# Layer 2's key softmax: maximum and difference taken by VectorE from the bank

**Profiler page.** One profiled execution on the slowest core, in us unless ns is written; L12 is line 12 of the kernel. 1 busy time (PEld: TensorE's weight loads), 2 busy tenths in 40 slices (PEclk: granted clock), 3 DMA queues, 4 the chain that ended last, 5 costly groups with the idle time before them and its releaser, 6 DMA issues.

```text
span 138.8 us, 3171 instructions; the slowest of 8 cores (136.1 to 138.8 us)
## 1 busy us (share of the span) xinstructions
PE 108.9 (78%) x1268; PEld 86.5 (62%) x1268; DVE 98.7 (71%) x243; ACT 60.8 (44%) x128; POOL 42.2 (30%) x58
## 2 busy tenths in 40 slices
PE   0896951499999799846797899887899799977550
PEld 0994641378886677633684686765788698856440
DVE  0279299745989959999777969965894428378783
ACT  3920441291167757321125628521524843593530
POOL 6000021792000000335725326062007653224430
PEclk9999996558999999999599999999999999999999
DMA  4999999983980000000000000000000000001003
GB/s 116 231 305 323 290 293 222 378 322 107 208 161 0 0 5 0 0 7 0 0 0 0 0 0 2 5 0 0 2 0 5 5 0 0 5 0 43 5 0 113
DMA packets 4622, 10.94 MB, mean 79 GB/s; under 512 B 472, under 2 KB 3416, under 8 KB 4064
## 3 DMA queue, kind: packets, MB, share of 16 engines
q1 hardware_dynamic: 4048, 10.37, 26.6%
q10 hardware_dynamic: 560, 0.38, 0.9%
HBM read 10.20 MB, written 0.55 MB: 77 GB/s over the span
## 4 chain that ended last, share of the span: by engine, by line
PE 53%; DVE 21%; ACT 9%; issue 6%; POOL 5%; DMA 2%; DVEq 0%; POOLq 0%; ACTq 0%
PE bank L525 17%; PE bank L534 7%; PE bank L778 3%; PE bank L645 3%; PE bank L569 3%; PE bank L579 3%; PE bank L613 2%; PE bank L660 2%; DMA x<-in_x 2%; PE bank L541 2%; ACT q1t L412 2%; PE bank L684 2%; PE bank L672 2%; ACT vbd L505 2%; PE bank L794 2%
## 5 line engine op out<-in xcount | busy, mean ns | idle before, releaser
L525 PE MATMUL bank<-ht,w 128*128 128x256 f32 x48 | 14.7, 474 | 1.2 <-ACT ht L451 1.1
L525 PEld LDWEIGHTS bank<-ht,w 128*128 128x128 f32 x48 | 11.3, 243 | 4.0 <-ACT ht L451 1.3
L525 PE MATMUL bank<-orow,w 128*128 128x80 f32 (+1 forms) x64 | 11.5, 330 | 0.7 <-ACT orow L491 0.7
L534 PE MATMUL bank<-w,ht 128*128 128x256 f32 x48 | 11.4, 383 | 0.0
L525 PEld LDWEIGHTS bank<-orow,w 128*128 128x128 f32 x64 | 9.5, 191 | 1.7 <-ACT orow L491 0.9
L330 POOL TENSOR_TENSOR x<-h,sample_rows 128x512 f32<-128x512 f32 x2 | 2.5, 1261 | 25.4 <-DVE h L1020 25.4
L534 PEld LDWEIGHTS bank<-w,ht 128*128 128x128 f32 x48 | 9.0, 191 | 1.4 <-ACT ht L488 0.2
L363 POOL TENSOR_TENSOR z<-z,max 128x320 f32<-128x320 f32 x8 | 5.8, 728 | 11.4 <-DVE max L1155 11.4
L515 ACT ACTIVATE probt<-bank 128x512 f32<-128x512 f32 x8 | 4.7, 597 | 7.6 <-PE bank L807 7.4
L995 DVE SCALAR_TENSOR_TENSOR kbd<-bank,small 128x512 f32<-128x512 f32 x8 | 5.5, 744 | 3.2 <-PE bank L525 3.2
L1151 DVE TENSOR_TENSOR z<-bank,tmask 128x160 f32<-128x160 f32 x16 | 4.4, 316 | 3.8 <-PE bank L794 3.8
(11 more groups left out here) (160 smaller groups left out, 268.0 us busy)
## 6 DMA issues: line engine op xcount, KB each, us to landing
w<-in_w SPq DMA_DIRECT2D x2, 1024.0 KB, 16.7
w<-in_w SPq DMA_DIRECT2D x1, 1792.0 KB, 26.9
sample_rows<-kept SPq DMA_DIRECT2D x2, 768.0 KB, 7.8
first_w<-in_first_w SPq DMA_DIRECT2D x1, 1280.0 KB, 9.5
rowvec<-in_rowvec SPq DMA_DIRECT2D x1, 902.0 KB, 14.9
adj<-in_adj SPq DMA_DIRECT2D x1, 880.0 KB, 22.9
cond_row<-in_cond SPq DMA_DIRECT2D x2, 256.0 KB, 19.9
out<-q1t SPq DMA_DIRECT2D x4, 128.0 KB, 1.9
```

The source lines that it names most:

```text
L525: i = pe.matmul(dst[:, mh * n:(mh + 1) * n], W(name, k, mh * P, mh * P + P), rhs(k), start=(k == 0), stop=(k == KC - 1))
L534: i = pe.matmul(dst[:, t * C:(t + 1) * C], src[:, k, t * P:(t + 1) * P], W(name, k), start=(k == 0), stop=(k == KC - 1))
```

**Starting point.**

- time, median of 3 runs (lowest to highest): 141.6 us (140.76 to 148.05)
- time of the profiled execution: 140.58 us
- its span on the slowest core, core 3 (all cores): 138.8 us (136.1 to 138.8)
- TensorE matmul busy: 108.9 us, 78%
- VectorE busy: 98.7 us, 71%
- ScalarE busy: 60.8 us, 44%
- GpSimd busy: 42.2 us, 30%
- chain that ended last, by engine: TensorE 53%, VectorE 21%, ScalarE 9%, GpSimd 5%

**Reference program.**

```python
xn = layer_norm(x, norm_g, norm_b)
q = (xn @ Wq + bq).reshape(B, T, H, dh)
k = (xn @ Wk + bk).reshape(B, T, H, dh)
v = (xn @ Wv + bv).reshape(B, T, H, dh)
q = softmax(q, axis=-1)          # over the 16 channels of a head
k = softmax(k, axis=1)           # over the 64 rows of a sample
ctx = einsum('bnhd,bnhl->bhdl', k, v)
y = einsum('bnhd,bhdl->bnhl', q, ctx).reshape(B, T, D)
...
return x + gate_msa * h          # h: norm, scale and shift, silu, projection of y
```

**Patch.** VectorE waits for the key projection itself. It takes the negated maximum straight from the bank, subtracts the key bias from that (a 128 x 8 operation), and then forms bank + bias + the corrected maximum in one `scalar_tensor_tensor` for each half of 128 x 256, into `k2t`. ScalarE's evacuation and GpSimd's subtraction of the keys are gone. The strings in `ORDER` are new for all four engines.

```diff
 ORDER = {
-    "act": "ippaiia01i0100101000110a0011011a11000aa0001101011100110100001001101101111010a1a1",
-    "pool": "ia0i1i1a00a0a0011a001101i1011001000i11011011",
-    "pe": "pqppqqpapqqpqpqa0a1011a000110000100100a101011aa0111110a0000001001101101101010010a1010010a01001101a1110001011111100111",
-    "dve": "ppqapqpqpqpqa01010101j01000011a1000101010j111010j01aa10000a1000000110011101110110110j101001011100001111101011",
+    "act": "ppiaaai01ii10001a00a1a00a001101101a1110000011001101001101000011001110110101111",
+    "pool": "iai0110ai0a0a011100i1i0a100101001011011011",
+    "pe": "pqpqqppaqpqpqpqa010aa1a10a0011000010010a010010101101111a10000000100a11011011001a010010010101001001111110001101111010111a",
+    "dve": "papqpqqppqpqa01010101j10a00001110000a111100j1101j00110000100000101001101a110111001j1010100111100011011101a011",
 }
 # GpSimd, group(g)
-                pool.wait_ge(*done("l2_kmax", g))
-                kk = k2t[g][:].rearrange("p k (b r) -> p (k b) r", b=GB)
-                pool.tensor_tensor(kk, kk, bc(kmax[g][:].rearrange("p k b -> p (k b)"), 2, S), ALU.add).then_inc(s["l2_ksub", g], 1)
-                yield
 # ScalarE, group(g)
-                act.wait_ge(*done("l2_k", g))
-                for k in range(KC):
-                    i = act.activation(k2t[g][:, k], halves(A_)[:, k], ACT.Identity, bias=V("L2bk", k))
-                i.then_inc(s["l2_kt", g], 1)
-                yield
 # VectorE, group(g)
-                dve.wait_ge(*done("l2_kt", g))
+                dve.wait_ge(*done("l2_k", g))
                 kk = k2t[g][:].rearrange("p k (b r) -> p (k b) r", b=GB)
-                dve.tensor_reduce(kmax[g][:].rearrange("p k b -> p (k b)"), kk, AX.X, ALU.max, negate=True).then_inc(s["l2_kmax", g], 1)
+                dve.tensor_reduce(kmax[g][:].rearrange("p k b -> p (k b)"), A_.rearrange("p (k r) -> p k r", r=S), AX.X, ALU.max,
+                                  negate=True).then_inc(s["l2_kmax", g], 1)
+                dve.wait_ge(*done("l2_kmax", g))
+                dve.tensor_tensor(kmax[g][:], kmax[g][:], bc(V("L2bk"), 2, GB), ALU.subtract).then_inc(s["l2_kmaxb", g], 1)
+                dve.wait_ge(*done("l2_kmaxb", g))
+                for k in range(KC):
+                    i = dve.scalar_tensor_tensor(k2t[g][:, k].rearrange("p (b r) -> p b r", b=GB), halves(A_)[:, k].rearrange("p (b r) -> p b r", b=GB),
+                                                 V("L2bk", k), bc(kmax[g][:, k], 2, S), ALU.add, ALU.add)
+                i.then_inc(s["l2_ksub", g], 1)
                 yield
```

More of the change, by code:

```diff
@@ L44 @@
 ORDER = {
-    "act": "ippaiia01i0100101000110a0011011a11000aa0001101011100110100001001101101111010a1a1",
-    "pool": "ia0i1i1a00a0a0011a001101i1011001000i11011011",
-    "pe": "pqppqqpapqqpqpqa0a1011a000110000100100a101011aa0111110a0000001001101101101010010a1010010a01001101a1110001011111100111",
-    "dve": "ppqapqpqpqpqa01010101j01000011a1000101010j111010j01aa10000a1000000110011101110110110j101001011100001111101011",
+    "act": "ppiaaai01ii10001a00a1a00a001101101a1110000011001101001101000011001110110101111",
+    "pool": "iai0110ai0a0a011100i1i0a100101001011011011",
+    "pe": "pqpqqppaqpqpqpqa010aa1a10a0011000010a010010101101111a10000000100a11011011001a010010010101001001111110001101111010111a",
+    "dve": "papqpqqppqpqa01010101j10a00001110000a111100j1101j00110000100000101001101a110111001j1010100111100011011101a011",
 }
@@ L58 @@
     "l1_moved": "l1_h l1_qt l1_vbd l1_ots",
-    "l2_moved": "l2_xn l2_kt l2_ke l2_qe l2_ek l2_eq l2_h l2_e0 l2_e1",
+    "l2_moved": "l2_xn l2_ke l2_qe l2_ek l2_eq l2_h l2_e0 l2_e1",
     "l3_moved": "l3_xts l3_sft l3_qt0 l3_qt1 l3_vbd",
     "l1_vectors": "l1_x l1_hv l1_kbd0 l1_kbd1 l1_h1 l1_a l1_x2",
-    "l2_vectors": "l2_kmax l2_qb l2_qmax l2_vs l2_ksum l2_krec l2_qsum l2_qrec l2_ctxs0 l2_ctxs1 l2_yr0 l2_yr1 l2_hv l2_s0 l2_s1 l2_og l2_x3",
+    "l2_vectors": "l2_kmax l2_kmaxb l2_ksub l2_qb l2_qmax l2_vs l2_ksum l2_krec l2_qsum l2_qrec l2_ctxs0 l2_ctxs1 l2_yr0 l2_yr1 l2_hv l2_s0 l2_s1 l2_og l2_x3",
     "l3_vectors": "l3_nz l3_sf l3_kbd0 l3_kbd1",
-    "pool_sums": "l1_xb l1_hb l2_xb l2_ksub l2_qsub l3_qn l3_qb l3_sfb",
+    "pool_sums": "l1_xb l1_hb l2_xb l2_qsub l3_qn l3_qb l3_sfb",
     "norm_parts": "n1_st n1b_st n2_st n2b_st",
```

**Estimate beforehand.** TensorE and VectorE together were taken to hold the stretch from 64 to 93 us. At best 0.8 us gained per group, against 0.4 to 0.9 us lost on VectorE, was netted to -0.5 us: 141.6 to about 141.0 us, range 138.5 to 143.3.

**After the run.** The kernel now needs 2.1% more time.

The changed kernel took 2.1% longer: the ratio of its time to that of the kernel before is 1.0211, with a 95% interval of 1.0169 to 1.0253. Four of its executions took 144.26 to 144.81 us, three of the kernel before 140.76 to 141.6 us.

What follows compares the result with a forecast made beforehand.

Steps and rivals of the forecast that it cites:

- about 1.05 us more on VectorE per group: Key softmax: two 128x256 sums at 0.43 us each and a 128x8 operation at 0.2 us, 2.1 us for both groups.
- Some 0.8 us less: Group 0's key chain, evacuation's start to exponential's end: from 3.34 us to about 2.5 us with handovers.
- the keys were not what came last: Group 0 before the change: VectorE's query sum waited only 0.24 us for TensorE, at 72.08 us.
- 0.4 us lost on the queries of group 0: Key work ends near 72.5 us, so the query sum, its maximum and all behind start about 0.4 us later.
- The idle time before the key maximum: Group 0: VectorE loses its idle 0.43 us before the key maximum, set against the later query sum.
- at most 0.9 us unless TensorE has projections to fill it: Group 1's key work now precedes group 0's second normalization on VectorE, costing at most 0.9 us.
- 0.2 us at VectorE's next normalization: Group 1's norm scale goes ahead of group 0's query subtraction on GpSimd, which may win 0.2 us.
- The way to a slower time that the forecast named: All 2.1 us of added VectorE work on the path, refitted turns holding TensorE: 144.5 us; slower by over 2%: 0.17.

**Why the prediction was wrong.**

The forecast was 141.0 us, a gain of half a microsecond, in a range of 138.5 to 143.3. The kernel took about 144.5 us, 2.1% more than before.

**The main cause: two sums of 128x256 per group, moved to VectorE, stand there ahead of the query softmax and of the other group's output gate, and both were on the path. A second loss overlaps with this one: the adjacency reduction's new place on VectorE.** With the old order on all engines the new arithmetic took 1.025 of the time before (1.0185 to 1.0322). With those sums alone left out, in the same order, it took 1.005 (1.0014 to 1.0088). The kernel before, with the same operations added to VectorE and nothing taken away, took 144.96 us where it had taken 142.05. So in the old order the 1.76 us of sums (2 x 0.88 us) cost about 2.0%, some 2.9 us.

In the new order the two losses do not simply add up. Leaving out the sums alone took the ratio from 1.021 only to 1.015 (1.0097 to 1.0200), and the intervals overlap. Leaving them out and moving the adjacency reduction back behind group 0's second residual sum took it to 1.003 (0.9992 to 1.0067); with the reduction there, the sums are worth 1.3% (1.016 against 1.003). The profiles show a likely reason. In the changed kernel, from group 0's key projection to group 1's, each core lost TensorE's full clock in one of two places: cores 1, 2, 5 and 6 in group 0's key projection (2.85 to 3.78 us instead of 1.99), the other four behind the wait for the queries (sixteen matmuls in 2.00 to 2.08 us instead of 1.16). With the sums alone left out the second place kept its clock on all cores, but four cores still lost it in the first, among them the two slowest.

Step by step:

1. *The costs and what moves: right.* The forecast put about 1.05 us more on VectorE per group, and the trace shows 0.88 us for the sums and 0.17 us for the 128x8 operation. Reading the bank instead of the evacuated copy cost next to nothing: the maximum took 0.66 us from the bank and 0.65 us from the copy. The Trainium skill, page "VectorE: DVE Perf Modes", section "The perf-mode tier table (the rule you actually need)", puts this reduction at single rate wherever its operand lies, and these two numbers agree.

2. *"Some 0.8 us less" on the key chain, booked as a gain of up to 0.8 us per group: the step that failed first.* The chain did get shorter, but the forecast itself had read that the keys were not what came last, and then put their gain into the sum. (Nor does that sum come out: 0.8 us won twice less both losses, 0.4 and 0.9 us, leaves 0.3 us and not 0.5.) Behind the keys TensorE waits for the queries. With the new arithmetic in the old order, on one and the same core, TensorE turned the keys at 72.02 us instead of 72.41, but the query sum began at 71.22 us instead of 70.48, and TensorE stood 1.79 us for the queries instead of 0.67. What the keys won, this wait took back, and it ended 0.73 us later than before.

3. *0.4 us lost on the queries of group 0: under-sized.* It was 0.74 us on that core. The idle time before the key maximum, which the forecast set against it, was already in its 0.4 us (it let VectorE start at 70.73 us), and it was there only on core 3, the slowest of the profile before (0.43 us); on the other seven VectorE went straight from the statistics into the maximum. Core 3 was also the only one on which group 0's key projection took 3.60 us before the change; it took 1.99 us on the others. The rows that the forecast read were those of the exception.

4. *TensorE's clock: not in the sum.* On that core TensorE stood 1.79 us instead of 0.67 before it turned the queries, and from the turning to the next key projection it was granted 0.65 of its clock instead of 1.00; the sixteen matmuls right behind the turning ran at 0.50, the lower level of 1.2 GHz, and took 2.08 us instead of 1.16, four more 1.11 instead of 0.66. The delay grew from 0.74 us to 1.68 us by the next projection: 0.94 us, more than the VectorE delay ahead of it. The Trainium skill, page "TensorE: Matmul & The Clock Gate", section "What's actually happening", calls the lower clock the default that activity releases, not a boost that is granted at times; these rows fit that, with 1.00 until the queries were turned, 0.50 behind it, and full clock again in the next key projection (1.99 us for eight matmuls in both kernels). The length of that one wait does not settle it: with the sums left out, in the same order, TensorE stood 1.63 us on the same core and the sixteen matmuls took 1.16 us. How much of the whole kernel's loss is clock is not shown apart from the sums: with the sums left out and the adjacency reduction moved back, three cores still lost the clock behind the queries (2.02 to 2.07 us for the sixteen matmuls), and that kernel took 1.003.

5. *Group 1, "at most 0.9 us unless TensorE has projections to fill it": the wrong place.* The forecast priced the new turn, key work ahead of group 0's second normalization. That turn is no loss: put back, the kernel took 1.030 (1.0235 to 1.0371) against 1.021 (1.0169 to 1.0253), and VectorE then waited 1.21 us for the scale with the keys at hand. The cost is the work itself. In either order it precedes group 1's query sum and group 0's output gate, and in the old order the delay grew there from 1.68 to 2.92 us.

6. *The refitted order: one loss overlooked.* The forecast credited GpSimd's order with 0.2 us at VectorE's next normalization (on the slowest cores of the two profiles the wait of 0.45 us there is gone) and did not look at where the adjacency reduction had gone on VectorE: 1.95 us, now ahead of group 0's second residual sum. Without the two sums, moving it back took the ratio from 1.015 (1.0097 to 1.0200) to 1.003 (0.9992 to 1.0067). It delays the normalization that TensorE waits for, and the key projection behind that wait then ran at half clock on some cores (3.78 us against 1.99 us for the same eight matmuls; in the profiles four cores lost clock there, two with the reduction moved back). With the sums in place, moving it back gave a ratio 0.5% lower, which the intervals don't separate. New and old order came out alike with the new arithmetic (1.021 and 1.025), so something else in the new order may win as much with the sums in place; without the sums, new order with the reduction moved back and old order are alike too (1.003 and 1.005).

The way to a slower time that the forecast named, all added VectorE work on the path and 144.5 us, is near to what happened, and its time is what was measured. That the time fits so well is partly luck: it had the VectorE work on the path, but neither the matmuls that then ran at the lower clock nor the adjacency reduction's place.

Not settled: whether a part of the new order wins back what the adjacency reduction loses, and which. VectorE's old string among the other engines' new ones took 1.068, with GpSimd waiting 13.70 us for a layer 3 maximum that VectorE takes late in its old order, and so tells nothing of it.

**What to carry to other kernels.**

Look at what stands behind the moved work on its new engine, not at the chain that it shortens: a shorter chain is worth nothing when another one joins it and ends later, and the engine that took the work delays that one. Here an engine busy for 24 of 29 us, beside a TensorE just as full, had no room for 2 us, however idle the engines were that gave it up. Before reading a forecast off the slowest core, see whether it is like the others: here it was the only one whose key projection ran slow. Where the matmul engine's wait gets longer, price the matmuls behind it at both clock levels, and look at every core, since the slowest one sets the time.

**What the runs showed of the hardware.**

The clock was the surprise. In one execution of one program, with the two sums left out in the new order, eight matmuls of the key projection took 1.99 us on core 1 and 3.78 us on core 2, after the same wait of 1.11 us right before them and waits of 0.74 and 1.12 us before the transposes ahead of it. The projection ahead of those had run slow on both (3.47 and 3.09 us, against 1.99 us for a like one before it). So cores that run the same program side by side can be at different levels at the same step, after small differences in what went before; what decides it on a core stays open.
